# Projecting 26 of 157 edge block pairs during the mixture stage of a two-layer graph network

### What is the reference?

```python
# layer 0, mixture: 8 experts, top 2
logits = tokens @ router_w.T
rw, re = jax.lax.top_k(jax.nn.softmax(logits, axis=-1), 2)
...
for e in range(8):
    h = jax.nn.gelu(tokens @ w1[e] + b1[e], approximate=False)
    out = out + combine[:, e:e + 1] * (h @ w2[e] + b2[e])
...
# layer 1, edge messages
x = h[src] + edge_rel_emb          # 40000 x 256, edge_rel_emb is an input
hid = jax.nn.relu(x @ W1 + b1)
msg = hid @ W2 + b2
agg = jax.ops.segment_sum(msg, dst, num_segments=num_nodes)
```

### What was edited?

The pairs 2, 8, 14, ... 152 (26 of them) are projected in the mixture, copied by ScalarE and stored to DRAM; the edge loop loads these results into the ring slot that the attributes would have had, and VectorE adds them from there. In the mixture 3 pairs stand before the dispatch's counting, 7 before its sums over tiles, 2 before the expert loop, 11 in it (half a pair with every second tile) and 3 behind it. Two of the eight accumulator banks go to the projection: the row transposes and the second matmul now have one bank each instead of two.

```diff
+EARLY = [6 * i + 2 for i in range(26)]
 def mixture(...):
-        turned, up, back, down = banks[:, 0:2], banks[:, 2:4], banks[:, 4:6], banks[:, 6:8]
+        turned, up, back, down = banks[:, 0], banks[:, 1:3], banks[:, 3:5], banks[:, 5]
+        ATTRS, KEPT = 4, 2
+        BEFORE, COUNTED, FOUND, LOOPED = 3, 10, 12, 23
+        pair_bank = lambda i: banks[:, 6 + i % 2, :].rearrange("p (n d) -> p n d", n=2)
 # SyncE
+                def load_pair(i):
+                    if i < len(EARLY):
+                        if i >= ATTRS:
+                            sp.wait_ge(pair_ready, i - ATTRS + 1)
+                        ...
+                def store_pair(i):
+                    sp.wait_ge(pair_kept, i + 1)
+                    sp.dma_start(early[i], pair_row[:, i % KEPT]...).then_inc(pair_stored[i % KEPT], 16)
+                sp.dma_start(first_w[:], by_block(A["gnn1_W1"])).then_inc(first_loaded, 16)
+                for i in range(ATTRS):
+                    load_pair(i)
                 load_rows(sp, xn_rows...)
-                for e in range(EXPERTS):
+                for e in range(EXPERTS // 2):
+                    load_expert(e)
                 ...
+                for i in range(LOOPED):
+                    load_pair(i + ATTRS)
+                    store_pair(i)
+                    if i < EXPERTS // 2:
+                        load_expert(EXPERTS // 2 + i)
                 ...
+                for i in range(LOOPED, len(EARLY)):
+                    store_pair(i)
+                for u in range(KEPT):
+                    sp.wait_ge(pair_stored[u], 16 * (len(EARLY) // KEPT))
 # TensorE
-                    if i >= 2:
-                        pe.wait_ge(turn_kept, i - 1)
+                    if i >= 1:
+                        pe.wait_ge(turn_kept, i)
 ...
-                    if i >= 2:
-                        pe.wait_ge(result_ready, i - 1)
+                    if i >= 1:
+                        pe.wait_ge(result_ready, i)
+                def project_block(i, n):
+                    if n == 0:
+                        pe.wait_ge(pair_loaded[i % ATTRS], 16 * (i // ATTRS + 1))
+                        if i >= 2:
+                            pe.wait_ge(pair_kept, i - 1)
+                    for f in range(KB):
+                        last = nc.tensor.matmul(pair_bank(i)[:, n, :], pair_attr[:, i % ATTRS, ...], first_w[:, f, :], ...)
+                    if n == 1:
+                        last.then_inc(pair_ready, 1)
+                project_pairs(0, BEFORE)
                 way.tensor_steps(pe, gate)
+                project_pairs(BEFORE, COUNTED)
                 origin.tensor_steps(pe, found)
+                project_pairs(COUNTED, FOUND)
 ...
                         bring_down(i, experts[i % 3])
+                    if i % 2 == 1 and 0 < i < 4 * (LOOPED - FOUND):
+                        project_block(FOUND + i // 4, i // 2 % 2)
+                project_pairs(LOOPED, len(EARLY))
 # ScalarE
+                def keep_pair(i):
+                    act.wait_ge(pair_ready, i + 1)
+                    if i >= KEPT:
+                        act.wait_ge(pair_stored[i % KEPT], 16 * (i // KEPT))
+                    nc.scalar.activation(pair_row[:, i % KEPT], pair_bank(i), ACT.Copy).then_inc(pair_kept, 1)
                 gate.scalar_steps(act)
+                for i in range(COUNTED - 1):
+                    keep_pair(i)
                 origin.scalar_steps(act)
+                for i in range(COUNTED - 1, FOUND):
+                    keep_pair(i)
 ...
+                    if i % 4 == 0 and 0 < i <= 4 * (LOOPED - FOUND):
+                        keep_pair(FOUND + i // 4 - 1)
+                for i in range(LOOPED, len(EARLY)):
+                    keep_pair(i)
 def load_attributes(...):
+    if k in EARLY:
+        sp.dma_start(attr[:, k % ATTR_RING, :], early[EARLY.index(k)]).then_inc(attr_loaded[k % ATTR_RING], 16)
+        return
 def edge_messages(...):
+    late = [k for k in range(PAIRS) if k not in EARLY]
 ...
-                        project(k)
+                        if k not in EARLY:
+                            project(k)
 ...
+                        if k in EARLY:
+                            dve.wait_ge(attr_loaded[k % ATTR_RING], (k // ATTR_RING + 1) * 16)
+                            rows = attr[:, k % ATTR_RING, :].rearrange("p (n d) -> p n d", n=2)
+                        else:
+                            dve.wait_ge(projected_ready, late.index(k) + 1)
+                            rows = projected[:, late.index(k) % BANKS, 0:width, :]
-                        nc.vector.tensor_tensor(pair_slots(k), projected[:, k % BANKS, 0:width, :], gathered[:, at:at + width, :],
+                        nc.vector.tensor_tensor(pair_slots(k), rows, gathered[:, at:at + width, :],
```

More of the change, by code:

```diff
@@ L1629, in tensor_steps, with mixture @@
         last.then_inc(self.found, 1)
-def mixture(p, c, A, state, x, xn, xn_T, first_w, first_b):
+def mixture(p, c, A, state, x, xn, xn_T, first_w, first_b, early):
     nc = p.nc
@@ L1654, in mixture @@
         router = sb("router", [128, KB, LANE])
-        logits_T = sb("logits_T", [EXPERTS, NODES])
         w1 = sb("w1", [128, EXPERTS * KB * DIM])
@@ L1663, in mixture @@
         result = sb("result", [128, RESULTS, DIM])
-        answer = [xn[:, :, 0:DIM], sb("answer", [P, TILES, DIM])[:]]
+        second = sb("answer", [P, TILES, DIM])
+        answer = [xn[:, :, 0:DIM], second[:]]
+        logits_T = second[0:EXPERTS].rearrange("p t d -> p (t d)")[:, 0:NODES]
+        ATTRS, KEPT = 4, 2
+        BEFORE, COUNTED, FOUND, LOOPED = 3, 10, 12, 23
+        pair_attr, pair_row = sb("pair_attr", [128, ATTRS, 2 * DIM]), sb("pair_row", [128, KEPT, 2, DIM])
+        pair_loaded = [sem(f"pair_loaded{u}") for u in range(ATTRS)]
+        pair_stored = [sem(f"pair_stored{u}") for u in range(KEPT)]
+        first_loaded, pair_ready, pair_kept = sem("first_loaded"), sem("pair_ready"), sem("pair_kept")
+        pair_bank = lambda i: banks[:, 6 + i % 2, :].rearrange("p (n d) -> p n d", n=2)
         cleared, router_loaded, w_loaded, stored = sem("cleared"), sem("router_loaded"), sem("w_loaded"), sem("stored")
@@ L1675, in mixture @@
         by_expert = lambda a: a.rearrange("e n -> (e n)").partition_broadcast(128)
-        WEIGHTS = 2 * EXPERTS + 4
+        WEIGHTS = 2 * EXPERTS + 3
         def owner(engine, i):
@@ L1686, in _, with load_expert @@
                 sp.dma_start(router[:, :, 0:EXPERTS], by_block(A["router_T"])).then_inc(router_loaded, 16)
-                load_rows(sp, xn_rows.rearrange("(t p) d -> p t d", p=P), xn[:, :, 0:DIM], stored)
-                for e in range(EXPERTS):
+                def load_pair(i):
+                    if i < len(EARLY):
+                        if i >= ATTRS:
+                            sp.wait_ge(pair_ready, i - ATTRS + 1)
+                        s, j = EARLY[i] // SET_PAIRS, EARLY[i] % SET_PAIRS
+                        sp.dma_start(pair_attr[:, i % ATTRS, :], A["edge_attr_sets"][s][:, j * 2 * DIM:(j + 1) * 2 * DIM]).then_inc(pair_loaded[i % ATTRS], 16)
+                def store_pair(i):
+                    sp.wait_ge(pair_kept, i + 1)
+                    sp.dma_start(early[i], pair_row[:, i % KEPT].rearrange("p n d -> p (n d)")).then_inc(pair_stored[i % KEPT], 16)
+                def load_expert(e):
                     mine = slice(e * KB * DIM, (e + 1) * KB * DIM)
@@ L1691, in _ @@
                     sp.dma_start(w2[:, mine].rearrange("p (k n) -> p k n", k=KB), by_block(A["ffn0_w2"][e])).then_inc(w_loaded, 16)
+                sp.dma_start(first_w[:], by_block(A["gnn1_W1"])).then_inc(first_loaded, 16)
+                for i in range(ATTRS):
+                    load_pair(i)
+                load_rows(sp, xn_rows.rearrange("(t p) d -> p t d", p=P), xn[:, :, 0:DIM], stored)
+                for e in range(EXPERTS // 2):
+                    load_expert(e)
                 sp.dma_start(b1[:], by_expert(A["ffn0_b1"])).then_inc(w_loaded, 16)
                 sp.dma_start(b2[:], by_expert(A["ffn0_b2"])).then_inc(w_loaded, 16)
-                sp.dma_start(first_w[:], by_block(A["gnn1_W1"])).then_inc(w_loaded, 16)
                 sp.dma_start(first_b[:], A["gnn1_b1"].partition_broadcast(P)).then_inc(w_loaded, 16)
+                for i in range(LOOPED):
[3 more added lines that the diff above has]
+                        load_expert(EXPERTS // 2 + i)
                 clear(sp, done)
@@ L1733, in turn @@
                     pe.wait_ge(got[i % RING], 16 * (i // RING + 1))
-                    if i >= 2:
-                        pe.wait_ge(turn_kept, i - 1)
+                    if i >= 1:
+                        pe.wait_ge(turn_kept, i)
                     for k in range(KB):
-                        last = nc.tensor.transpose(turned[:, i % 2, k * 128:(k + 1) * 128], rows[:, i % RING, k * 128:(k + 1) * 128], c.ident[:])
```

(72 more changed lines are left out.)

### What does the profiler show before the change?

The page is one execution under the profiler, slowest core; times in us unless marked ns, Lnnn a source line. Parts: engine busy times, 40 slices in busy tenths (PEclk is TensorE's granted clock), DMA queues, the critical chain, the costliest instruction groups (busy, mean ns, idle before and its releaser), DMA issues. The chain is left out here.

```text
span 1492.7 us, 22783 instructions
## 1 busy us (share of the span) xinstructions
PE 1191.6 (80%) x7604; PEld 924.0 (62%) x7604; DVE 749.2 (50%) x2376; ACT 452.8 (30%) x916; POOL 596.1 (40%) x698
## 2 busy tenths in 40 slices
PE   3877788878727887264999999998998779985997
PEld 2777788455615555153777777776876564554886
DVE  6999951566774333662444444443445260143332
ACT  2577740413112222021333333333332233330110
POOL 3466620004034666105556666666566100002442
PEclk9899999988757999677999999999999899996999
DMA  5000000400071222635555555555555108467551
GB/s 119 1 2 2 2 2 3 108 4 1 5 243 56 83 80 85 140 117 162 163 163 170 168 169 169 170 168 168 160 172 173 34 27 264 103 156 209 177 187 52
DMA packets 97275, 165.62 MB, mean 111 GB/s; under 512 B 15505, under 2 KB 59181, under 8 KB 96773
## 3 DMA queue, kind: packets, MB, share of 16 engines
q1 hardware_dynamic: 71669, 90.69, 20.8%
q0 software_dynamic: 25488, 73.39, 16.4%
HBM read 138.40 MB, written 27.63 MB: 111 GB/s over the span
## 5 line engine op out<-in xcount | busy, mean ns | idle before, releaser
L2270 POOL DMA_INDIRECT em_gathered<-edge_table,el_which x313 | 301.7, 964 | 186.0 <-DVE em_hidden L2360 107.1
L2282 PE MATMUL em_projected<-em_w,em_attr 128*128 128x256 f32 x1252 | 295.2, 390 | 27.2 <-DVE em_hidden L2360 15.6
L2282 PEld LDWEIGHTS em_projected<-em_w,em_attr 128*128 128x128 f32 x1252 | 241.7, 195 | 73.0 <-issue 39.8
L2360 DVE TENSOR_TENSOR em_hidden<-em_projected,em_gathered 128x512 f32<-128x512 f32 (+1 forms) x157 | 107.3, 685 | 196.6 <-PE em_projected L2282 92.4
L2382 ACT ACTIVATE em_hidden<-em_hidden 128x512 f32<-128x512 f32 (+1 forms) x157 | 98.4, 627 | 260.3 <-DVE em_hidden L2360 214.1
L434 POOL TENSOR_SCALAR nm_hot_a<-nm_order,ek_places 128x125 bf16<-128x125 int16 x150 | 99.7, 673 | 50.0 <-PE nm_banks L558 46.4
L446 DVE TENSOR_SCALAR nm_hot_key<-nm_key_order,ek_keys 128x100 bf16<-128x100 int16 x500 | 117.5, 261 | 0.0
L2765 PE MATMUL oe_banks<-oe_wd,xn_T 128*128 x432 | 99.3, 384 | 0.0
L2693 POOL DMA_INDIRECT oe_hidden<-oe_table,oo_node x27 | 26.0, 963 | 178.1 <-DMA oe_table<-state 127.2
L445 DVE TENSOR_SCALAR nm_hot_a<-nm_order,ek_places 128x125 bf16<-128x125 int16 x350 | 94.0, 271 | 0.0
L2765 PEld LDWEIGHTS oe_banks<-oe_wd,xn_T 128*128 128x128 f32 x432 | 81.4, 193 | 10.3
(11 more groups left out here) (484 smaller groups left out, 2260.2 us busy)
## 6 DMA issues: line engine op xcount, KB each, us to landing
em_attr<-in_edge_attr_sets SPq DMA_DIRECT2D x156, 256.0 KB
oe_table<-state SPq DMA_DIRECT2D x20, 448.0 KB
oe_wd<-in_ffn_Wd SPq DMA_DIRECT2D x8, 1024.0 KB
em_gathered<-edge_table,el_which POOLq DMA_INDIRECT x313
mx_w<-in_ffn_w SPq DMA_DIRECT2D x16, 256.0 KB
oe_table<-state SPq DMA_DIRECT2D x1, 2248.8 KB
state<-in_x SPq DMA_DIRECT2D x5, 448.0 KB
state<-in_x SPq DMA_DIRECT2D x1, 2240.0 KB
```

What stands on the lines that cost most here:

```text
L2270: nc.gpsimd.indirect_dma_start(out=gathered[:, n % GATHERED, :], out_offset=None, in_=table, in_offset=bass.IndirectOffsetOnAxis(ap=lanes. ...
L2282: last = nc.tensor.matmul(projected[:, k % BANKS, n % 2, :], attr[:, k % ATTR_RING, (n % 2 * KB + f) * 128:(n % 2 * KB + f + 1) * 128], w1 ...
L2360: nc.vector.tensor_tensor(pair_slots(k), projected[:, k % BANKS, 0:width, :], gathered[:, at:at + width, :], ALU.add).then_inc(pre_ready, 1)
```

### How fast was the old version?

| | us |
|---|---|
| median of 3 runs | 1489.13 (1483.71 to 1490.95) |
| profiled execution | 1494.73, span 1492.7 |
| TensorE (PE) busy | 1191.6 (80%) |
| VectorE (DVE) busy | 749.2 (50%) |
| GpSimd (POOL) busy | 596.1 (40%) |
| ScalarE (ACT) busy | 452.8 (30%) |
| edge projection, line 2282 | 295.2 busy, x1252 |
| mixture stage | about 408 to 642 |
| edge loop | about 677 to 1177 |

### Did it help?

Change in run time: +1.1%.

The kernel after takes 1504.08 us (1498.05 to 1510.11, ten runs) beside 1488.54 us before in the same comparison: a ratio of 1.0112, with an interval of 1.009 to 1.0133. It is slower by about 1.1%, where a gain, to 1464 us, was forecast. The profiled execution took 1506.79 us with a span of 1505.0 us.

A forecast was written before the change was run, and what follows sets the result against it. The prediction took TensorE to bound the edge loop, with the moved projections partly hidden in the mixture's idle time: 1489 - 44 (edge loop) + 9 (dispatch) + 10 (expert loop) = about 1464 us, range 1443 to 1483 us.

The forecast's parts named there:

- TensorE sets the pace in the edge loop, since it is busy 450 of 500 us: Edge loop: TensorE is the limit, so 26 pairs less take 47.5 us from the engine that sets the end.
- the largest term: Edge loop: 44 us gained of the 47.5 us of projections removed, since some waits come back.
- GpSimd is idle 198 of 500 us, so it should not take over: Edge loop: GpSimd's 314 instructions leave it idle 198 of 500 us, so it should not become the limit.
- The mixture's terms: Mixture: 9 us of delay in the dispatch and 10 us lost in the expert loop, the rest in idle time.
- the first term: Dispatch: seven pairs at half clock take about 25.6 us, partly in a 17.29 us idle time; 9 us of delay.
- The pairs behind the loop: End of the mixture: the last three pairs cost nothing, in 40.22 us of TensorE's idle time.
- the two accumulators cut to one bank: Mixture: should cost little, because their readers finish before the next tile needs them.
- The strongest way to the other side: Dispatch held 25 us by stores, expert loop takes 20, gathers limit edge loop's gain to 38: 1496 us; slower: chance 0.04.
- the sum: Whole kernel: 1489 - 44 + 9 + 10 = about 1464 us.

The follow-up runs named there:

- the mixture's part alone: Changed kernel's mixture, which projects and stores the 26 pairs, with the edge loop of the kernel before, which projects them again: 1505.94 us, ratio 1.0107.
- the edge loop's part alone: Kernel before with its mixture kept; edge loop skips the 26 projections and adds those pairs' raw attributes: 1486.36 us, ratio 0.9979.
- 141 fills: Kernel before with direct loads for gathers, plus GpSimd filling an unread scratch tile in place of each gather: 1427.59 us, ratio 0.9544.

### Why was the prediction wrong?

The main cause. In the edge loop the gathers that GpSimd issues set the pace, not TensorE's work. While GpSimd issues indirect gathers one on another, what TensorE has finished reaches VectorE late, and VectorE's add then holds GpSimd up, because its ring of 12 blocks is full. In the kernel before a round of four pairs lasts eight gathers of 1.25 us and a pause, 12.5 us; with the 26 pairs taken out the rounds are uneven, 6 to 14 gathers, at the same rate (129 gathers from 800 to 1000 us beside 128). With GpSimd's gathers replaced by direct loads of as many bytes, the kernel fell from 1486.81 to 1425.47 us. The same 26 projections left out were worth 0.5 us with the gathers in place and 42.3 us without them (1425.47 to 1383.15). With all gathers issued but none waited for, the kernel stayed at 1.0003 of its time: the wait is not for the gathered rows.

Point by point:

- "TensorE sets the pace in the edge loop, since it is busy 450 of 500 us." This step failed, and with it the largest term, 44 us of gain; the loop gave back under 3 us (509.1 to 506.4), because the gathers and TensorE's late results set its pace. 90% busy was taken for bound. The pairs per 200 us tell it: 64 before and 64 after, 72 with direct loads, where TensorE is busy 100 of 100 us, and 76 when the 26 projections are left out there as well. Four pairs take 200 x 4 / 64 = 12.5 us when the gathers set the pace and 200 x 4 / 72 = 11.1 us when TensorE does: the two lie so close that a share of busy time does not tell them apart.
- "GpSimd is idle 198 of 500 us, so it should not take over." It failed as well. Nearly all of that idle time belongs to the rounds: 0.30 us between gathers, and a pause of about 2.7 us after eight of them, which ends only with VectorE's add. From 800 to 1000 us both kinds together came to 77.4 us before and 79.5 us after, with 128 and 129 gathers. GpSimd's idle time was never free to it.
- The sign was in the profile before. VectorE's add had 47.3 us of idle time in 200 us that ended with "issue", in which it waited for nothing that the profile shows, though it stands behind an engine whose matmuls had ended. An add began 5.55 us after the first matmul of its pair; with direct loads it took 1.98 us.
- The mixture's terms, 9 us for the dispatch and 10 us for the expert loop, came out somewhat high: the edge loop starts 15.2 us later. The tile numbers are summed 6.5 us later, and the stage behind the mixture opens 13.7 us later. That the first term came near was partly luck. It was worked out from 3.65 us a pair at half the clock; from 445 to 455 us, where four of those seven pairs ran, the granted clock was 1.00 and a pair took 1.97 us; the delay came from ScalarE's copies, which waited for stores, so that pairs came up to 2.67 us apart and the sum of the tile numbers waited for ScalarE. The pairs behind the loop did hide in the idle time there, which went from 40.22 to 34.75 us while three pairs took 5.34 us. With the mixture's part alone the kernel took 1505.94 us, ratio 1.0107, which is all that the change costs. What the two accumulators cut to one bank cost of this was not measured by itself.
- The strongest way to the other side was named as gathers that set the pace, which was right, but priced at 6 us of the 44. They took nearly all of it. With the two measured figures in their places the sum reads 1489 + 15 - 3 = 1501 us, beside 1504.08 measured.
- The lower clock in the loop (0.92 after, 0.96 before) looks like a cause and is not one. From 800 to 1000 us TensorE stood idle 25.4 us where it had been 14.5, and the clock fell from 1.00 to 0.96 there; the mean of a projection record over the loop grew from 390 to 399 ns, which is little beside the sixth of the projections that was taken out. With the edge loop's part alone the clock fell too (0.95 and 0.98 in the two windows from 800 to 1000 us, 1.00 before), and the time did not change; by itself that would not tell the clock from the gathers. The direct loads do: at a clock of 1.00, as before, the same work went at 72 pairs instead of 64.

What stays open is how a gather delays TensorE's results: whether the matmuls themselves end late or only their signals. The Trainium skill, page "Perfetto Trace Analysis", section "Tensor Engine Instruction (MATMUL, LD_WEIGHTS)", says that the profiler estimates a matmul's end and that the semaphore is raised only when the accumulator memory has acknowledged the write. This case agrees with the caution: a recorded end of about 855.4 us was not told until 859.04 and not acted on by VectorE until 859.12. Nor was it tried whether plain transfers issued by GpSimd do the same as indirect ones, and the direct loads read neighbouring rows, so the issuing is not separated from scattered reading, nor from the transfers still under way. Every execution here comes with a recorded span, and beside the gathers a part of the semaphore records is missing (280 of TensorE's 316 raises in the loop are kept, all of them with direct loads), so no run shows whether the delay is the same when nothing is recorded.

A further way for GpSimd to hold VectorE up would be the memory port that they share. The Trainium skill, page "Trainium Architecture — The Big Picture", section "What this means for kernel authors", calls that sharing an exclusive lock. No run here shows it as a cost: beside the gathers VectorE's add took 685 ns, without any work of GpSimd 692 ns, and 141 fills in 200 us left the kernel at 1427.59 us.

### What carries over to other kernels?

An engine that is busy 90% of a stage is not yet the one that sets its end: look for a round that repeats, find the engine whose instructions fill it without slack, and count its idle time as its own when it is spent waiting for something that its own instructions hold up. When the consumer of a matmul starts microseconds after the recorded end and the profile names "issue", "remote" or a transfer that has nothing to do with it, look at what GpSimd was issuing at that moment, and, where the trace keeps them, at the times at which semaphores were raised. Test the suspected bound by removing work from it before paying to move that work elsewhere: here leaving out the 26 projections alone already showed that there was nothing to gain.

### What did the runs show of the hardware?

A dense run of indirect gathers (0.95 us each, 0.30 us apart) goes with TensorE's results being told to the other engines microseconds after their recorded end: 4.3 to 5.2 us (medians) for three attention steps, 0.01 us with direct loads of the same 128 KB blocks. At the end of a run of eight, VectorE's add began 3.8 us after the recorded end of its pair and 1.7 us after the last gather; with direct loads it began 1.98 us after its pair's first matmul, which leaves no such delay. What VectorE and ScalarE tell is not delayed beside the gathers (0.01 us in the median). The direct loads cost the loop nothing visible: they landed 3.4 us (median) after their issue, and the memory moved 190 GB/s instead of 169.
